# A compressed interaction network with a tower: the second super's x sorted in the head, loads and small roundings reordered

**Profiler page.** How to read it: one execution, slowest core, us unless ns; L and a number is a source line. 1 busy time by engine, 2 the same in 40 slices (tenths; PEclk the granted TensorE clock), 3 DMA queues, 4 the chain that set the end, 5 groups by cost and what they waited for, 6 DMA issues and landing times.

```text
span 879.6 us, 15084 instructions
## 1 busy us (share of the span) xinstructions
PE 844.8 (96%) x3640; PEld 677.9 (77%) x3640; DVE 801.4 (91%) x2552; ACT 724.1 (82%) x2379; POOL 750.5 (85%) x692
## 2 busy tenths in 40 slices
PE   4879989999999999999999999999999999999998
PEld 3467868788787878878787887878788787878875
DVE  4369999999999999999999999999999999999965
ACT  3567978989898898988888898988898888888861
POOL 6577988989999898989999898999989899877861
PEclk9998999999999999999999999999999999999999
DMA  7782530706234170804417080531707053250000
GB/s 220 117 156 75 125 47 24 147 9 153 13 100 72 35 137 10 159 7 108 63 42 129 10 161 5 123 48 48 124 15 156 4 136 35 66 102 1 0 2 1
DMA packets 104827, 65.59 MB, mean 75 GB/s; under 512 B 79521, under 2 KB 90401, under 8 KB 100770
## 3 DMA queue, kind: packets, MB, share of 16 engines
q1 hardware_dynamic: 98530, 58.85, 34.1%
q0 software_dynamic: 4096, 2.11, 1.6%
q10 hardware_dynamic: 2112, 3.67, 1.2%
HBM read 59.43 MB, written 5.16 MB: 73 GB/s over the span
## 4 chain that ended last, share of the span: by engine, by line
PE 66%; DMA 9%; DVE 9%; SPq 7%; ACT 4%; issue 4%; POOL 0%; DVEq 0%; ACTq 0%
PE P L926 18%; PE P L929 18%; PE P L932 18%; DMA R<-x_dram 7%; DVE acc L803 5%; PE acc L919 3%; PE acc L920 3%; ACT t L608 3%; PE acc L921 3%; SPq L333 2%; SPq L361 1%; DMA x_dram<-x_sorted 1%; DVE z_lo L736 1%; SPq L348 1%; DVE zb L729 1%
## 5 line engine op out<-in xcount | busy, mean ns | idle before, releaser
L608 ACT ACTIVATE t<-P,xT 128x128 f32<-128x128 f32 x2048 | 585.3, 388 | 64.9 <-PE P L932 53.8
L453 POOL TENSOR_TENSOR t<-t 128x512 f32<-128x512 f32 x384 | 498.4, 1298 | 77.9 <-ACT t L608 65.5
L803 DVE SCALAR_TENSOR_TENSOR acc<-P,xT,acc 128x128 f32<-128x128 f32 x1664 | 467.4, 341 | 22.0 <-PE P L932 18.8
L926 PE MATMUL P<-w_hi,u_hi 128*128 128x512 f32 x1024 | 406.7, 397 | 4.0 <-DVE sums L813 3.2
L929 PE MATMUL P<-w_lo,u_hi 128*128 128x512 f32 x1024 | 400.8, 391 | 0.0
L932 PE MATMUL P<-w_hi,u_lo 128*128 128x512 f32 x1024 | 400.4, 391 | 0.0
L926 PEld LDWEIGHTS P<-w_hi,u_hi 128*128 128x128 f32 x1024 | 192.6, 188 | 54.0 <-ACT t L608 4.5
L932 PEld LDWEIGHTS P<-w_hi,u_lo 128*128 128x128 f32 x1024 | 192.7, 188 | 42.8 <-DVE u_lo L762 0.4
L929 PEld LDWEIGHTS P<-w_lo,u_hi 128*128 128x128 f32 x1024 | 192.8, 188 | 39.7 <-issue 1.0
L444 POOL DMA_INDIRECT gathered<-tables,rows x128 | 122.9, 960 | 21.3 <-issue 7.6
L574 ACT ACTIVATE z_hi<-zb 128x512 fp32r<-128x512 f32 x120 | 75.9, 632 | 37.4 <-DVE zb L729 37.4
(11 more groups left out here) (107 smaller groups left out, 379.6 us busy)
## 6 DMA issues: line engine op xcount, KB each, us to landing
R<-x_dram SPq DMA_DIRECT2D x60, 512.0 KB, 8.5
X<-x_dram SPq DMA_DIRECT2D x136, 64.0 KB, 2.2
X<-x_dram SPq DMA_DIRECT2D x60, 128.0 KB, 2.7
w_raw<-w ACTq DMA_DIRECT2D x8, 256.0 KB, 5.7
gathered<-tables,rows POOLq DMA_INDIRECT x128, 2.5
x_plain<-gathered SPq DMA_DIRECT2D x15, 128.0 KB, 1.7
x_dram<-x_sorted SPq DMA_DIRECT2D x30, 64.0 KB, 1.8
xT<-x_plain SPq DMA_DIRECT2D x15, 128.0 KB, 12.9
```

What stands on the lines that cost most here:

```text
L453: pool.tensor_tensor(total, total, t[:, s, k, :], ALU.add).then_inc(pool_step, 1)
L608: op = act.activation(t[:, b % 2, i, N * j:N * j + N], P[:, a % A_BANKS, N * j:N * j + N], ACT.Copy, scale=x_of(S, e, q, 4 * i + j))
L803: dve.scalar_tensor_tensor(product if step == CHAIN - 2 else at, product, x_of(S, e, q, 4 * HALF + step), before, ALU.mult, ALU.add).then_ ...
L926: pe.matmul(dst, hi, w1_hi[:, columns], start=True, stop=False)
```

**Starting point.**

| | before |
|---|---|
| median of 3 runs | 881.49 us |
| profiled execution, its time / its span | 881.37 / 879.6 us |
| TensorE (PE) busy | 844.8 us, 96% |
| VectorE (DVE) busy | 801.4 us, 91% |
| ScalarE (ACT) busy | 724.1 us, 82% |
| GpSimd (POOL) busy | 750.5 us, 85% |
| PE busy, 0 to 22 / 22 to 44 / 44 to 66 us | 10.28 / 17.81 / 17.16 us |
| PE busy, 110 to 132 us | 18.70 us |
| PE busy, 220 to 440 us | 218.54 us |

**Computes.**

```python
B, F, D, N = 512, 32, 32, 128
e = stack([tbl_f[ids[:, f]] for f in range(F)], axis=1)      # (512, 32, 32) gathered rows

prev, outs = e, []
for W in (filter_0, filter_1):                               # (32*32, 128), (32*128, 128)
    z = einsum('bhd,bmd->bhmd', e, prev).reshape(B, -1, D)
    prev = relu(einsum('bpd,pn->bnd', z, W[0]))              # (512, 128, 32)
    outs.append(prev)
z = sum(concatenate(outs, axis=1), axis=-1)                  # (512, 256)

h = concatenate([z, dense_ctx], axis=1)                      # 16 dense columns
h = relu(h @ W_top1 + b_top1)                                # 512 wide
h = relu(h @ W_top2 + b_top2)                                # 256 wide
y = h @ W_top3                                               # (512, 1)
```

**Patch.** It moves the sort of the second super's x from chunk 0 to the head on ScalarE, ahead of the first rounding of u. On the sync engine the second super's sorted x is stored first, then come the first super's second xT, the second super's X16, X and R, its plain store and its turned xT; the third super's move follows at once, then the indicator, then the tower weights and dense columns. For later supers the plain store goes behind the sorted stores. In chunk 0 the first layer's five steps stand at 15, 17, 19, 21 and 25. The dense rounding moves from chunk 3 to chunk 7, and some step numbers move by one to three.

```diff
@@ -58,19 +58,20 @@
 
 X_AT = 0
 Z1_AT = (1, 4, 10, 13)
-Z1_HI_AT = (3, 7, 11, 17)
-Z1_LO_AT = (3, 7, 11, 17)
-
-
-X16_AT = 20
-Z16_AT = (15, 22)
-ROUND_AT = (19, 27)
-Z16_LO_AT = (18, 28)
-L1_AT = (7, 13, 15, 22, 23)
+Z1_HI_AT = (3, 6, 10, 17)
+Z1_LO_AT = (3, 7, 11, 18)
+
+
+X16_AT = 18
+Z16_AT = (15, 20)
+ROUND_AT = (19, 24)
+Z16_LO_AT = (18, 26)
+L1_AT = (7, 13, 17, 22, 23)
+L1_FIRST_AT = (15, 17, 19, 21, 25)
 U_HI_AT = 23
 U_AT = 26
 U_LO_AT = 24
-S1_AT = {(0, 30): 0, (1, 14): 1}
+S1_AT = {(0, 28): 0, (1, 15): 1}
 
 
 SORT_AT = 5
@@ -395,25 +396,23 @@
                     .then_inc(r0_rest, 16)
             sp.wait_ge(z16_ready, 1)
             load_x16(sp, 0, x016_loaded[1])
-            load_xt0(1)
 
             def move(S):
-                write_plain(S)
                 sp.wait_ge(sorted_ready, S)
                 for e in range(2):
                     write_x(S, e, x_sorted[:, S % 2, e, :], x_written)
+                write_plain(S)
                 load_x(S)
                 load_xt(S)
 
-            move(1)
-            for dst, src in ((wt1[:, :, :], w_top1.rearrange("(k p) n -> p k n", p=128)),
-                             (wt2[:, :, :], w_top2.rearrange("(k p) n -> p k n", p=128)),
-                             (wt3[:, :], w_top3), (bt1[:, :], b_top1), (bt2[:, :], b_top2)):
-                sp.dma_start(dst, src).then_inc(tower_in, 16)
-            sp.dma_start(dense[:, :], dense_t).then_inc(dense_in, 16)
-            sp.dma_start(wt1_dense[:, :], w_top1_dense).then_inc(dense_in, 16)
-
-            sp.wait_ge(ind_set, 2)
+            sp.wait_ge(sorted_ready, 1)
+            for e in range(2):
+                write_x(1, e, x_sorted[:, 1, e, :], x_written)
+            load_xt0(1)
+            load_x(1)
+            write_plain(1)
+            load_xt(1)
+            move(2)
             sp.dma_start(ind_dram, ind[:, :, :].rearrange("p w s -> p (w s)")).then_inc(ind_written, 16)
             sp.wait_ge(ind_written, 16)
             row = 3 * SB
@@ -429,7 +428,15 @@
             sp.wait_ge(ind_written, 16 * 10)
             sp.dma_start(ind[:, :, :].rearrange("p w s -> p (w s)"), ind_dram).then_inc(ind_loaded, 16)
 
-            for S in range(2, SUPERS):
+            for dst, src in ((wt1[:, :, :], w_top1.rearrange("(k p) n -> p k n", p=128)),
+                             (wt2[:, :, :], w_top2.rearrange("(k p) n -> p k n", p=128)),
+                             (wt3[:, :], w_top3), (bt1[:, :], b_top1), (bt2[:, :], b_top2)):
+                sp.dma_start(dst, src).then_inc(tower_in, 16)
+            sp.dma_start(dense[:, :], dense_t).then_inc(dense_in, 16)
+            sp.dma_start(wt1_dense[:, :], w_top1_dense).then_inc(dense_in, 16)
+
+            sp.wait_ge(ind_set, 2)
+            for S in range(3, SUPERS):
                 move(S)
 
             sp.wait_ge(y_ready, 2)
@@ -652,6 +659,7 @@
             load_x0(act, (2, 3))
             copy_x(0)
             round_z16(0)
+            sort_x(1)
             round_u(0)
 
             for c in range(CHUNKS):
@@ -684,15 +692,15 @@
                             relu_u(m)
                     if e == 1 and n == (S2_AT if m < CHUNKS else S2_LAST_AT) and S > 0:
                         copy_s2(S - 1)
-                    if e == 0 and n == SORT_AT and S + 1 < SUPERS:
+                    if e == 0 and n == SORT_AT and 0 < S < SUPERS - 1:
                         sort_x(S + 1)
                     if c > 0 and n == POS_AT:
                         positive(c - 1)
-                    if c == 3 and n == 4:
+                    if c == 7 and n == 4:
 
                         act.wait_ge(dense_in, 32)
                         act.activation(dense_parts[:, :], dense[:, :], ACT.Copy).then_inc(dense_hi_ready, 1)
-                    if c == 3 and n == 7:
+                    if c == 7 and n == 7:
                         act.activation(wt1_dense_parts[:, :], wt1_dense[:, :], ACT.Copy).then_inc(dense_hi_ready, 1)
                         act.wait_ge(tower_in, 16 * 5)
 
@@ -872,7 +880,7 @@
                             low_u(m)
                     if (e, n) in S1_AT:
                         sum_u(S, S1_AT[(e, n)])
-                    if c == 3 and n == 11:
+                    if c == 7 and n == 11:
                         dve.wait_ge(dense_hi_ready, 2)
                         dve.tensor_tensor(dense_parts[64:128, :], dense[64:128, :], dense_parts[64:128, :].bitcast(F32),
                                           ALU.subtract).then_inc(dense_lo_ready, 1)
@@ -1053,8 +1061,9 @@
                     if kind == "T":
                         tail_part(parts_now)
                         parts_now += 1
-                    if m < CHUNKS and n in L1_AT:
-                        layer1(m, L1_AT.index(n))
+                    steps = L1_AT if c else L1_FIRST_AT
+                    if m < CHUNKS and n in steps:
+                        layer1(m, steps.index(n))
                     if e == 1 and n == (CLOSE_AT if m < CHUNKS else CLOSE_LAST_AT) and S > 0:
                         if S == 1:
                             pe.wait_ge(ind_loaded, 16)
```

**Predicted.** From about 44 us TensorE was taken as the limit, with VectorE close behind. Terms: 7 + 2 + 2 - 1 = 10, so 881.5 - 10.5 = 871 us, range 866.5 to 876.

**Effect.** The kernel now needs 0.62% less time.

The changed kernel takes 875.52 us (median of 20 executions, 870.39 to 880.18) against 881.71 us of the kernel before (20 executions, 877.33 to 883.89). The medians differ by 6.2 us; the ratio of the two kernels, as estimated from these executions, is 0.9938, with a 95% interval of 0.9923 to 0.9953: faster by 0.6%, about 5.5 us. The execution that was profiled is one of the fastest of the twenty: 870.77 us, span 869.0 us.

What follows compares the result with a forecast made beforehand.

Steps and rivals of the forecast that it cites:

- the second super's R: Chunk 1: written and issued earlier, R lands near 57 us, about when VectorE asks; 7 of 7.8 us come back.
- the dense rounding: Moved to chunk 7, where VectorE is less behind and product banks hide part of TensorE's 3.0 us wait: 2 us back.
- why R lands earlier: Sync engine's queue: x written first starts R about 3.6 us earlier; weights and turned xT move behind it.
- the first chunk: Layer 1 held TensorE 2.6 us for z; its steps now follow tiles needing no z: about 2 us back.
- the third first-layer step: Among the other moved steps, said to act on waits too small to matter: 0 to 1 us together.
- the sort in the head: Ahead of the first u rounding, the sort may wait for the last gathers: a cost of about 1 us.
- the late indicator: Missing at chunk 3's sums, holds TensorE about 8 us; R gains nothing, dense wait returns: 885 us; slower given 0.03.

**Why the prediction was partly right.**

**The main cause, as forecast: the second super's R**, the operand that VectorE needs for the first layer and the sync engine reads back from `x_dram`. The forecast had R land near 57 us and 7 us come back. It landed at 56.91 us, where it was 64.08 us before, and chunk 1 (counted from 0, each from its rounding of u to the next) went from 32.90 to 25.58 us in the profiled executions. With the old order of the sync engine's queue put back into the changed kernel, and nothing else, the time was 880.45 us, that of the kernel before (ratio 1.0001, 0.9976 to 1.0026); the changed kernel took 875.12 us on the same chip. So the order of the queue carries 5.3 us, about the gain as a whole; the other parts of the change cancel. A reason for less than 7 is that R has no slack: in three profiled executions (the changed kernel twice, and once with its third first-layer step at 15) VectorE waited 1.4 to 1.7 us for R, and chunk 1 took 25.6 to 25.9 us. In two others, with the dense rounding put apart and with it back in chunk 3, it waited 2.5 us; TensorE then stood 2.1 us, its clock fell, and chunk 1 took 28.2 us. These two are the slowest executions of their kernels, so how often that happens is not known.

**Right in sum, off in its parts: why R lands earlier.** The forecast gave 3.6 of some 7 us to the earlier issue, and the rest to the weights and the turned xT that no longer share the DMA engines with R. The last R load was issued 4.6 us earlier (45.85 instead of 50.48 us) and took 11.06 instead of 13.60 us. But with the old order put back, beside those transfers again, it took 11.98 us, and 11.06 to 11.76 us in five profiled executions with the new order. So in those runs the sharing cost under 1 us, and most of the earlier landing is the earlier issue.

**About right: the first chunk.** About 2 us were expected from the later first-layer steps. Giving the first chunk the steps of the other chunks cost 1.9 us as medians (877.04 against 875.12 us, with overlapping intervals), with a wait of TensorE of 3.3 us. In the profiled executions before and after, chunk 0 itself went from 23.22 to 22.01 us.

**The step that failed: the dense rounding.** The forecast was that "in chunk 7 VectorE is less behind and the product banks should hide part of it: 2 us come back". Chunk 3 did get 3.55 us shorter (29.28 to 25.73 us), but chunk 7 got 6.02 us longer (25.59 to 31.61 us): nothing came back, and between these two executions 2.5 us were lost. That is 4.5 us from the forecast and most of what separates the forecast 871 us from the measured ratio (0.9938 of 881.49 us is 876.0 us). Three things made it so.

- The banks hide little of a block this long. The block is three VectorE instructions, not the two that were counted: 0.69 us and two of 1.65 us, 4.0 us together. The chunk has nothing to do with the wait: with the rounding back in chunk 3 of the changed kernel TensorE stood 3.7 us there as well.
- The change moves the third first-layer step from 15 to 17, which the forecast took for harmless. At 15 its three products, about 0.7 us of TensorE's work, ran while VectorE was still rounding. Without them TensorE stood 3.7 us instead of 3.0 us; with that step alone back at 15 the wait was 3.0 us again.
- The clock then falls, which the forecast did not reckon with. In the changed kernel the granted clock read 0.59 over the four microseconds after the wait, a loss of about 1.6 us (4 us x 0.41). In the one profiled execution of the kernel before no fall followed its 3.0 us wait; with the step back at 15 a fall did follow one of 3.0 us, so the length of the wait alone does not decide it. What spared the profiled execution before stays open. In all six profiled executions of the changed kernel and its variants that keep the three instructions together, a fall followed them, and that chunk took 31.4 to 32.0 us. If the kernel before usually has that fall too, the move cost less than 2.5 us; that it gave any time back, no execution shows.

With the three instructions put apart, in chunks 7, 9 and 11, TensorE stood 0.3 us in chunk 7, the clock stayed at 1.00 there, and the kernel took 872.58 us, 2.5 us less than with them together in chunk 7, though the intervals of the two overlap.

**Not seen: the price of the sort in the head.** An expected 1 us did not show. The first rounding of u started at 27.08 us before and at 26.33 and 28.14 us in two executions of the changed kernel, so it varies more than the sort costs. Nor is its gain shown, as no run puts the sort alone back. An estimate: in chunk 0 it was done at 33.59 us in the kernel before, and the changed kernel's store goes out at 33.15 us, so the sort in the head brought the store about 0.4 us at most.

**Not met: the late indicator.** The strongest way to a slower kernel was to be an indicator that comes too late for the sums of chunk 3. In the changed kernel its load was issued at 114.2 us, its first product on TensorE ran at 125.3 us, and TensorE did not wait for it.

**Why one profile seemed to say otherwise.** The two profiled executions differ by 10.6 us, just the forecast, but chunks 0, 1, 3 and 7 make up only 6.1 us of that (-1.21 - 7.32 - 3.55 + 6.02). Of the rest, 0.75 us is an earlier start and 3.6 us lies in the 22 chunks 9 to 30, which took 560.0 us before and 556.4 us after. In the other runs with the changed order of the queue these chunks took 556.7 to 561.6 us, so that part is what one execution differs from another.

**What to carry to other kernels.**

Where a load is on the path, look at what stands ahead of it in its issuing queue, and at the store that it waits for; here the order of the queue was about the whole gain, with the store out 5.3 us earlier and the load behind it 4.6 us earlier. A side task that is moved must be priced where it lands, with the engine that has to wait for it: count all its instructions, look at what else TensorE has to do meanwhile, add the fall of the clock, and try short pieces in several chunks in place of one block. Before a gain of one per cent is read from two profiles, compare stages that the change doesn't touch.

**What the hardware showed that was not expected.**

The same VectorE subtraction of 32 partitions by 512 took 1.65 us twice in a row, and 0.69 us each when the two stood in different chunks. The timeline of the changed kernel shows GpSimd's additions of 128 by 512 beside them; that of the kernel with the instructions apart shows GpSimd still at a gather when the subtraction starts:

```profile
218.97 0.69 DVE L885 TENSOR_TENSOR dense_parts<-dense,dense_parts 64x512 fp32r<-64x512 f32 x1
219.26 3.21 POOL L460 TENSOR_TENSOR t<-t 128x512 f32<-128x512 f32 x2
219.69 3.32 DVE L888 TENSOR_TENSOR wt_dense_parts<-wt_dense,wt_dense_parts 32x512 fp32r<-32x512 f32 x2
```

```profile
273.55 0.96 POOL L451 DMA_INDIRECT gathered<-tables,rows  x1
274.18 0.68 DVE L889 TENSOR_TENSOR wt_dense_parts<-wt_dense,wt_dense_parts 32x512 fp32r<-32x512 f32 x1
274.52 1.47 POOL L460 TENSOR_TENSOR t<-t 128x512 f32<-128x512 f32 x1
```

Both operands of the subtraction are in SBUF, as are those of the additions; two additions take 3.21 us here, where a usual one takes 1.30 us. It looks as if the two engines took turns: 1.65 us is 0.69 us and 0.96 us of waiting. In chunk 9 the subtraction came first and kept its 0.68 us, and the addition that began beside it took 1.47 us. So it is not the distance alone that makes it short, but what GpSimd does when it starts. VectorE's z_lo subtraction of 128 by 512, one of whose operands lies in PSUM, took 0.67 to 0.68 us in the changed kernel beside such additions too. The Trainium skill's page "SBUF — State Buffer" (section "SBUF: two separate sides") says that a VectorE instruction with two SBUF inputs and a GpSimd instruction that reads SBUF share one pair of ports as an exclusive lock, and that the later one stands until the other is through. The traces agree with that; no run here kept the three together with GpSimd at rest.

The granted clock fell by half behind waits of TensorE of 2.1, 3.0 and 3.7 us, and did not fall behind one of 3.0 us in the kernel before.
